# Softmax layers of a four-layer transformer kernel: new places in the time tables, a new release of the first layer's expansions, another order of two expert projections

## The edit

Four things are changed, all in the softmax layers. (1) Places in the tables: in layers 0 and 2 "k" moves 0.2 slots ahead, and "q", "v" and what follows them 0.4 to 0.8 slots back; in layer 2 the center and scale steps of the normalization move back, and the four steps "rebuild" (projections of two experts each, whose errors "differ" and "square" turn into statistics) move from -27.7, -21.9, -18.3, -11.8 to -22.4, -20.0, -12.2, -9.8; in all three layers the turned attention and the output move 0.8 slots back, in layer 3 the output 2.4. (2) In layer 3 the maxima of the second group are no longer turned 0.8 slots late. (3) In layer 0 the expansion of a batch goes out in four bursts: before, pieces 0 and 1 went together, and 2 and 3 behind the third and fourth row of maxima; now 1, 2 and 3 go behind the third, fourth and fifth (the fifth is the first one of their own batch). (4) In layer 3 the projection "hidden" 1, which has its turn in the other bank, comes before "hidden" 0, and "mix" waits for both.

```diff
-            L.rows_late = 0.8 if biased else 0.0
-            L.behind_row = {0: 2, 1: 3, 2: 4} if biased else {2: 3, 3: 4}
+            L.behind_row = {0: {1: 3, 2: 4, 3: 5}, 2: {2: 3, 3: 4}, 3: {0: 2, 1: 3, 2: 4}}[n]
...
-                    turn = begin - LAST_MAX + (L.rows_late if g == 1 else 0.0)
+                    turn = begin - LAST_MAX
...
 (layer 0)
-                    (-40.0, "k", 0), (-39.2, "split_k", 0), (-37.6, "split_k_rest", 0),
-                    (-38.0, "q", 0), (-37.3, "split_q", 0), (-36.0, "v", 0), (-35.2, "add_v", 0)]
+                    (-40.2, "k", 0), (-39.4, "split_k", 0), (-37.4, "split_k_rest", 0),
+                    (-37.6, "q", 0), (-36.9, "split_q", 0), (-35.6, "v", 0), (-34.8, "add_v", 0)]
                 choose = [
-                    (-34.0, "logit", 0), (-33.2, "gate0", 0), (-32.2, "gate_exp", 0), (-31.5, "gate1", 0),
-                    (-29.6, "gate2", 0), (-25.6, "rank", 0), (-24.7, "slots", 0), (-23.0, "gates", 0)]
+                    (-33.2, "logit", 0), (-32.4, "gate0", 0), (-31.6, "gate_exp", 0), (-30.9, "gate1", 0),
+                    (-29.4, "gate2", 0), (-25.6, "rank", 0), (-24.7, "slots", 0), (-23.0, "gates", 0)]
...
-                    (48.2, "turn_att", 0), (48.9, "copy_att", 0), (50.2, "out", 0), (51.0, "add_out", 0)]
+                    (49.0, "turn_att", 0), (49.7, "copy_att", 0), (51.0, "out", 0), (51.8, "add_out", 0)]
...
 (layer 2)
-                    (-48.0, "center", 0), (-44.0, "scale", 0), (-42.0, "norm", 0), (-41.3, "copy_norm", 0),
-                    (-40.0, "k", 0), (-39.2, "split_k", 0), (-37.6, "split_k_rest", 0),
-                    (-38.0, "q", 0), (-37.3, "split_q", 0), (-36.0, "v", 0), (-35.2, "add_v", 0),
-                    (-34.0, "hidden", 0), (-33.3, "relu", 0), (-32.4, "hidden", 1), (-31.7, "relu", 1)] + [
-                    step for i in range(E2 // 2) for at in [-17.0 + 4.0 * (i - 1) if n == 0 and i else (-27.7, -21.9, -18.3, -11.8)[i]]
+                    (-46.5, "center", 0), (-43.4, "scale", 0), (-41.8, "norm", 0), (-41.1, "copy_norm", 0),
+                    (-40.2, "k", 0), (-39.4, "split_k", 0), (-37.4, "split_k_rest", 0),
+                    (-37.6, "q", 0), (-36.9, "split_q", 0), (-35.6, "v", 0), (-34.8, "add_v", 0),
+                    (-33.4, "hidden", 0), (-32.7, "relu", 0), (-31.8, "hidden", 1), (-31.1, "relu", 1)] + [
+                    step for i in range(E2 // 2) for at in [-17.0 + 4.0 * (i - 1) if n == 0 and i else (-22.4, -20.0, -12.2, -9.8)[i]]
                     for step in ((at, "rebuild", i), (at + 0.7, "differ", 2 * i), (at + 1.6, "square", 2 * i),
                                  (at + 0.8, "differ", 2 * i + 1), (at + 2.3, "square", 2 * i + 1))] + [
-                    (-4.5 if n == 0 else -7.8, "loss", 0), (-3.7 if n == 0 else -7.0, "choose", 0),
+                    (-4.5 if n == 0 else -6.3, "loss", 0), (-3.7 if n == 0 else -5.5, "choose", 0),
                     (39.0, "a", 0), (39.7, "copy_a", 0),
-                    (48.2, "turn_att", 0), (48.9, "copy_att", 0), (50.4, "out", 0), (51.4, "add_out", 0)]
+                    (49.0, "turn_att", 0), (49.7, "copy_att", 0), (51.0, "out", 0), (51.8, "add_out", 0)]
...
 (layer 3)
-                    (40.2, "hidden", 0), (40.3, "hidden", 1), (GELU_STEP + 0.2, "gelu", 0), (GELU_STEP + 0.3, "gelu", 1),
+                    (40.2, "hidden", 1), (40.4, "hidden", 0), (GELU_STEP + 0.2, "gelu", 1), (GELU_STEP + 0.3, "gelu", 0),
                     (67.2, "mix", 0), (68.2, "add_mix", 0),
-                    (72.2, "turn_att", 0), (72.9, "copy_att", 0), (74.0, "out", 0), (74.8, "add_out", 0)]
+                    (73.0, "turn_att", 0), (73.7, "copy_att", 0), (76.4, "out", 0), (77.2, "add_out", 0)]
...
                 def mix(pe, L, b, _):
                     take(pe, L, b, "mix")
-                    ready(pe, L, b, f"h{TOP3 - 1}")
+                    for k in range(TOP3):
+                        ready(pe, L, b, f"h{k}")
```

## The program it belongs to

```python
xn = _layernorm(x, axis=-1)
x = x + _L0_attn_ref(xn, ...) + _L0_ffn_ref(xn, ...)   # causal softmax; top 4 of 16 experts for each row
xn = _layernorm(x, axis=-1)
x = x + _L1_attn_ref(xn, ...) + _L1_ffn_ref(xn, ...)
xn = _layernorm(x, axis=-1)
x = x + _L2_attn_ref(xn, ...) + _L2_ffn_ref(xn, ...)   # causal softmax; one adapter of 8 for each batch
xn = _layernorm(x, axis=-1)
x = x + _L3_attn_ref(xn, ...) + _L3_ffn_ref(xn, ...)   # softmax with bias; 2 experts of 8 for each batch

# layer 2: the adapter is the one whose statistics (losses) are least
h = relu(einsum('btd,edh->ebth', x, Wd1) + bd1)
recon = einsum('ebth,ehd->ebtd', h, Wd2) + bd2
idx = argmin(mean((recon - x[None]) ** 2, axis=(2, 3)), axis=0)

# layer 3: two experts are chosen by the first row of a batch
h = gelu(einsum('bsd,bkde->bkse', x, W1g) + b1g)
o = einsum('bkse,bkef->bksf', h, W2g) + b2g
return sum(o, axis=1) / 2
```

## The kernel as it stood

| what | value |
|---|---|
| time, median of 3 runs | 2467.57 us (2463.65 to 2467.97) |
| profiled execution, its own time | 2473.23 us, span 2471.4 us |
| PE busy (share of the span) | 2204.7 us (89%) |
| DVE busy | 1552.6 us (63%) |
| ACT busy | 1251.9 us (51%) |
| layer 0, 100 to 200 us: PE, DVE, ACT busy | 94.72, 82.83, 59.12 us |
| layer 2, 1500 to 1600 us: PE, DVE, ACT busy | 90.77, 72.94, 56.76 us |
| layer 3, 2000 to 2100 us: PE, DVE, ACT busy | 93.20, 75.88, 65.57 us |

### Its profile

One profiled execution on the slowest core, in us unless ns is written; L12 is line 12 of the kernel. 1 busy time (PEld: TensorE's weight loads), 2 busy tenths in 40 slices (PEclk: granted clock), 3 DMA queues, 4 the chain that ended last, 5 costly groups with the idle time before them and its releaser, 6 DMA issues. The chain is left out here.

```text
span 2471.4 us, 45948 instructions
## 1 busy us (share of the span) xinstructions
PE 2204.7 (89%) x15686; PEld 1368.9 (55%) x15686; DVE 1552.6 (63%) x4383; ACT 1251.9 (51%) x2385; POOL 485.1 (20%) x527
## 2 busy tenths in 40 slices
PE   5899999999994799999996899989987999999998
PEld 3555555799993467667894344444453433444343
DVE  5788888111112588887432777777776777788773
ACT  3555555555543333332233455555553666666665
POOL 3444443000004444440002111111101000111100
PEclk8999999999996799999997699999998999999999
DMA  4222222587773101110563222111131111111110
GB/s 132 93 93 88 81 85 89 162 229 223 227 227 110 32 25 30 29 30 5 165 193 87 72 65 61 59 59 59 55 90 58 35 64 62 46 63 54 50 46 15
DMA packets 142985, 213.06 MB, mean 86 GB/s; under 512 B 23416, under 2 KB 96017, under 8 KB 142753
## 3 DMA queue, kind: packets, MB, share of 16 engines
q1 hardware_dynamic: 130544, 187.68, 24.9%
q0 software_dynamic: 10240, 20.99, 2.9%
q10 hardware_dynamic: 1968, 1.44, 0.2%
HBM read 157.98 MB, written 50.89 MB: 85 GB/s over the span
## 5 line engine op out<-in xcount | busy, mean ns | idle before, releaser
L639 ACT ACTIVATE arena<-bank 128x512 f32<-128x512 f32 x1152 | 669.3, 599 | 488.9 <-PE bank L629 296.0
L565 DVE TENSOR_REDUCE arena<-bank 128x1 f32<-128x512 f32 (+4 forms) x1216 | 718.6, 615 | 284.9 <-PE bank L554 172.7
L548 PE MATMUL bank<-arena 125*128 125x512 bf16 (+3 forms) x1536 | 463.7, 340 | 27.1 <-DVE arena L565 15.8
L618 PE MATMUL bank<-arena 128*128 128x512 bf16 (+3 forms) x1536 | 444.5, 330 | 22.2 <-DMA arena<-arena 12.0
L654 PE MATMUL bank<-arena 128*32 128x512 f32 (+3 forms) x3072 | 317.4, 496 | 0.8 <-ACT arena L639 0.7
L618 PEld LDWEIGHTS bank<-arena 128*128 128x128 bf16 x1536 | 139.1, 99 | 274.7 <-ACT arena L639 169.0
L971 POOL DMA_INDIRECT back_rows<-sorted_out,back_now x160 | 157.9, 987 | 509.1 <-issue 221.7
L548 PEld LDWEIGHTS bank<-arena 125*128 125x128 bf16 x1536 | 144.0, 100 | 182.0 <-DVE arena L565 99.3
L1254 ACT ACTIVATE arena<-bank,arena 128x256 f32<-128x256 f32 x316 | 130.2, 470 | 145.1 <-PE bank L1304 145.1
L1399 DVE TENSOR_TENSOR arena<-bank,arena 128x256 f32<-128x256 f32 x79 | 33.6, 425 | 268.2 <-PE bank L1075 268.2
L1075 PE MATMUL bank<-arena 128*128 128x128 f32 x1632 | 198.7, 276 | 0.3 <-ACT arena L1254 0.3
(11 more groups left out here) (269 smaller groups left out, 3385.4 us busy)
## 6 DMA issues: line engine op xcount, KB each, us to landing
arena<-k_parts SPq DMA_DIRECT2D x96, 288.0 KB
arena<-q_parts SPq DMA_DIRECT2D x96, 288.0 KB
arena<-in_L_ffn_w SPq DMA_DIRECT2D x79, 320.0 KB, 3.6
arena<-in_L_ffn_w SPq DMA_DIRECT2D x79, 258.0 KB, 2.8
arena<-sorted_in SPq DMA_DIRECT2D x102, 128.0 KB, 2.8
sorted_out<-arena SPq DMA_DIRECT2D x102, 128.0 KB, 3.5
arena<-in_L_ffn_w SPq DMA_DIRECT2D x23, 512.0 KB, 3.9
k_parts<-arena SPq DMA_DIRECT2D x24, 384.0 KB
```

The lines of the kernel that those rows point to most:

```text
L548: ins = pe.matmul(mx[:, k * w:(k + 1) * w], Qx[0:KMAX, h, q * P:(q + 1) * P], Kx[0:KMAX, h, 0:w], start=(k == 0 or not L.causal), stop=not ...
L565: ins = dve.reduce_max(L.mx[:, g % 2, q, heads[0]:heads[-1] + 1], mx[:, 0:w * len(heads) - far].rearrange("p (j k) -> p j k", k=w - far), ...
L618: ins = pe.matmul(st[:, c:c + w], Kx[:, h, kb * P:(kb + 1) * P], Qx[:, h, T - w:T], start=(c == 0), stop=not (L.causal or far), skip_group ...
L639: act.activation(L.probs[:, n % L.PR, 0:w], st[:, 0:w], ACT.Exp, scale=L.scale).then_inc(L.st_free.sem, 1)
```

## Forecast, written ahead of the run

TensorE, busiest in the softmax layers, was taken as the bound, through its waits: 15 + 7 + 10 - 8 = 24 us, of which 14 counted, giving 2453.5 us, 0.6% faster, within 2438 to 2467 us.

## On the chip

New time over old: 1.0043, so close to no change.

| kernel | median of runs | ratio to the kernel before, 95% interval |
|---|---|---|
| before | 2467.97 us (2463.61 to 2470.8) | |
| changed | 2480.09 us (2475.35 to 2487.53) | 1.0043 (1.0031 to 1.0054) |

The account below looks back on a forecast made before the run.

Parts of the forecast that it names:

- the worth of the change can be read from TensorE's waits alone: Softmax layers: TensorE is busiest and steps in table order; the change moves only waits, so its waits give the worth.
- Layer 3: 15 of 20.2 us of waits were to be won: Layer 3: waits of first expert projection 7.8, turned attention 6.9, turned maxima 5.5 us; 15 of 20.2 counted as won.
- Layer 0: 7 of 11 us of waits were to be won: Layer 0: scores wait 6.6 us for rows of maxima, query projection 4.4 for split keys; 7 of 11.0 counted.
- Layer 2: 10 us were to be won and 8 given back: Layer 2: query wait 6.7 and turned maxima 7.5 us, 10 of 14.2 counted; 14 "rebuild" waits grow, 8 us back.
- The way to a slower time: Layer 2: crowded statistics block VectorE and maxima 2 us a batch, 14 us; ends near 2476 us; slower chance 0.09.
- Of 24 us, 14 were to be kept: Whole kernel: a removed wait partly returns at the next one where VectorE is close behind, so 14 of 24 us counted.

## Review

### Why the prediction was wrong

The forecast was 2453.5 us, 0.6% faster, from waits of TensorE that the moved places would remove. The kernel took 2480.09 us, 0.43% slower. The step that failed is the rule that the worth of the change can be read from TensorE's waits alone: what the moves do to ScalarE's and VectorE's order in layer 2 was followed only in part, and what the output's move does to SyncE's queue in layer 3 was put at nothing.

**The main cause.** Two sets of places cost more than all removed waits gave.

- In layer 2 the statistics: with the four "rebuild" steps and the sum put back and the rest of the change kept, the kernel took 2467.57 us, and the layer went from 530.7 to 517.3 us (517.6 before the change). The last pair's "rebuild" stands at -9.8 now, and the next batch's addition of routed rows at -9.5 comes between it and its "differ" on VectorE; ScalarE stands 1.88 us in front of the square, exponentials queue behind it, and TensorE, which waits for both, stands with it. With the statistics put back ScalarE's waits for "differ" fell from 12.6 to 6.9 us in four batches, as before the change. Whether the crowding of two pairs or this one neighbour weighs more was not separated.
- In layer 3 the output: with it put back from 76.4 to 74.0 alone the kernel took 2471.84 us, and a batch 72.2 us in place of 72.3 to 75.2. SyncE loads the next experts, stores the result and expands the next batch behind the output. The rows of maxima of the third group land with the last packets of that expansion, 21.9 us behind the output in both kernels; a later output made the scores wait for them, 15.3 us in seven batches, and 0.6 with the output put back. Much of the price is the clock: the three batches in which TensorE ran 3.4 us at half clock behind that wait took 74.6 to 75.2 us, the other three 72.3 to 72.8.

The kernel with both the statistics and the output put back was not run, so how much of the forecast the rest of the change would have kept stays open.

**Layer 3: 15 of 20.2 us of waits were to be won.** Wrong, and this was the largest term. The three waits did shrink: that of the first expert projection for the division that frees its bank (7.8 us) and that of the turned maxima behind the output's addition (5.5) went, that of the turned attention for the last division fell from 6.9 to 5.3. But the step assumed that a removed wait is won when TensorE is the busiest engine. With only the two expert projections swapped, 7.8 us of waits went, 4.6 of them returned as a wait of the turned maxima for the later gelu, and a batch went from 72.1 to 71.6 us. The 5.5 us of the turned maxima behind the output's addition went together with the output's move, which is what made the scores wait for the rows; with the output in its old place and the maxima no longer turned late that wait was 11.5 us. All of layer 3's moves but the output's came to nothing together: up to 72.2 us a batch beside 72.1.

**Layer 0: 7 of 11 us of waits were to be won.** Counted were the scores' wait for rows of maxima sent by DMA (6.6 us) and the query projection's for the split of the keys (4.4). The number is near, 9.1 us, but in part by luck. The four bursts alone won 4.1; only 2.6 of the 6.6 us of waiting for rows lay in the batches behind the first output, where it went; the rest lay in the layer's filling. The moved places won the other 5.0, by difference, and hardly through the term that was counted: the query projection's wait fell only from 4.4 to 2.7 us, and the value projection behind it now waits 4.4 us for the split of the queries, which it did not before. Waits that the forecast had not counted went instead, of the turned attention (3.6 us) and of the experts' logits (2.8 us).

**Layer 2: 10 us were to be won and 8 given back.** Won were to be the query projection's wait and that of the turned maxima for "differ", given back the "rebuild" steps' wait for a freed bank. That is 2 us to the good, and the layer lost 13.1. Most of what was counted came about: the turned maxima's wait for "differ" went (it is 7.5 us again with the statistics put back), the "rebuild" steps wait 6.2 us more for the division (4.9 to 11.1). What was left out decided. The query's wait fell (7.1 to 4.1 us over the layer), but the value projection behind it then waited 6.5 us for ScalarE to split the queries, beside 2.7 before. And ScalarE's and VectorE's order behind a "rebuild" was not followed to its end: "differ", square and sum showed up as 14.4 us of waits in front of the sum. With the sum alone moved later those waits went and 15.3 us stood in front of the scores instead; the kernel took 2478.5 us, beside 2480.09.

**The way to a slower time.** The forecast named the crowded pairs of statistics, at 14 us, and 2476 us for the whole. Layer 2 lost 13.1. The way differs: not the maxima were blocked (TensorE's waits for a reduced block of maxima fell from 10.6 to 2.5 us over the layer) but ScalarE, in front of a square, and layer 3 lost 8.7 us on a way that was not named; so the near number is partly luck. A slower time was given a chance of 0.09, while the table of before had what was needed to see the neighbour: VectorE's addition of routed rows at -49.5, which is -9.5 of the batch before.

**Of 24 us, 14 were to be kept, as a removed wait partly returns.** This was a flat share where the places had to be followed one by one: layer 0 won 9.1 us, layer 2 lost 13.1 and layer 3 lost 8.7.

### What to carry to other kernels

In an order that a table fixes for every engine, a step's move is priced on each engine that takes part in it, and on every queue that is released by it: list what stands between the old and the new place on all of them, SyncE's queue of transfers too. A wait that leaves one line and comes back in another was a symptom; find the engine that stands idle with work queued behind it. And moves with unlike effects should be measured one by one: here a layer's gain of 9.1 us was buried under two losses of 13.1 and 8.7.

### What the runs showed of the hardware

A small transfer issued by another engine did not get past a large one here. The rows of maxima (12 KB, issued by ScalarE) were released 2.3 us after their issue when no expansion was under way (sent at 2088.0, next piece issued at 2090.3), and 6.2 us after it when SyncE had issued 576 KB 2.8 us earlier; packets ran until 2070.5, and the piece that waits for the rows was issued at 2070.7. The Trainium skill, "DMA: Bandwidth & Descriptors", section "Issuing engines are not separate DMA queues", says that transfers from the scalar, sync and gpsimd engines end up on the same 16 DMA engines and interleave. The trace agrees that ScalarE's issue gave the rows no lane of their own: 6.2 us beside 2.3.

The granted clock fell behind some of these waits. These windows of the changed kernel (stretch, length, busy times, PEclk) begin with the wait of 2.66 us:

```profile
2067.70:2072.00 4.30, 1.64 (x11) 0.47 (x12) 1.79 (x8) 1.47 (x4) 0.00 (x0) 1.00 0.09 35
2072.00:2075.40 3.40, 3.40 (x13) 0.69 (x6) 1.57 (x5) 1.41 (x4) 0.00 (x0) 0.50 0.38 120
2075.40:2080.00 4.60, 4.60 (x27) 1.85 (x26) 3.58 (x7) 3.29 (x7) 0.00 (x0) 1.00 0.10 41
```

For 3.4 us the clock is granted at 0.50, which is 1.2 GHz of 2.4, and eight matmuls of the attention (L653) take 1.70 us in place of 1.06:

```profile
2071.70 1.70 PE L653 MATMUL bank<-arena 128*32 128x512 f32 x8
...
2076.18 1.06 PE L653 MATMUL bank<-arena 128*32 128x512 f32 x8
```

In the batch ahead of it the same wait was 2.13 us, with no such stretch behind it; that batch took 72.7 us, this one 74.6. In the layer's other batches waits of 2.7 and 3.1 us had the stretch behind them and waits of 2.3 and 1.8 us had none. With the output alone put back the clock was granted in full from 1925 to 2366 us, six batches. It doesn't take a transfer, though: with the output put back and layer 2's sum moved later, two batches had 3.4 us at half clock behind a wait of 0.96 us for the gelu and shorter ones for VectorE, and took 73.8 us in place of 72.2, while other batches with the same waits had none. What decides between them stays open. The Trainium skill, "TensorE: Matmul & The Clock Gate", section "HAM oscillation — how this bites in real kernels", tells of matmuls that wait for a DMA, about 3 to 5 us in its example, and go on at the lower clock. The trace agrees in kind, with shorter waits: 2.66 to 3.1 us in this layer.
